# Key biases split and moved on other engines, and 22 tiles of maxima ahead of the first score

**Trace summary.** How to read it: one execution, slowest core, us unless ns; L and a number is a source line. 1 busy time by engine, 2 the same in 40 slices (tenths; PEclk the granted TensorE clock), 3 DMA queues, 4 the chain that set the end, 5 groups by cost and what they waited for, 6 DMA issues and landing times.

```text
span 789.3 us, 17626 instructions
## 1 busy us (share of the span) xinstructions
PE 753.4 (95%) x6286; PEld 224.7 (28%) x6289; DVE 650.3 (82%) x702; ACT 645.2 (82%) x1265; POOL 218.9 (28%) x344
## 2 busy tenths in 40 slices
PE   8499999999999999999999999999999999999996
PEld 3012222232222223332232223233232223222334
DVE  6688999789898888889888988889898988989214
ACT  4016999899988998889988998899988898888972
POOL 3300211063131432354123341354014220313032
PEclk9569999999999999999999999999999999999999
DMA  3626000034334000124344000124334000100000
GB/s 127 137 43 152 3 3 3 18 76 94 68 65 99 4 1 5 30 51 91 77 82 101 3 3 3 31 45 90 73 65 103 2 4 4 30 4 3 4 27 15
DMA packets 29512, 36.20 MB, mean 46 GB/s; under 512 B 8081, under 2 KB 18193, under 8 KB 29425
## 3 DMA queue, kind: packets, MB, share of 16 engines
q1 hardware_dynamic: 29424, 35.08, 20.5%
HBM read 18.94 MB, written 16.12 MB: 44 GB/s over the span
## 4 chain that ended last, share of the span: by engine, by line
PE 80%; DVE 11%; issue 3%; ACT 3%; DMA 2%; SPq 0%; DVEq 0%; POOLq 0%; POOL 0%; ACTq 0%
PE pv_bank L513 29%; PE score_bank L476 28%; DVE neg_max L971 9%; PE score_bank L522 7%; PE score_bank L683 4%; PE row_bank L495 3%; ACT probs L815 2%; PE score_bank L606 2%; PE pv_bank L616 1%; PE score_bank L664 1%; DMA stacked_max<-max_row 1%; PE score_bank L573 1%; DVE stats L852 1%; PE pv_bank L712 0%; PE score_bank L646 0%
## 5 line engine op out<-in xcount | busy, mean ns | idle before, releaser
L971 DVE TENSOR_REDUCE neg_max<-row_bank 128x1 f32<-128x1024 f32 x512 | 606.6, 1218 | 89.6 <-PE row_bank L495 85.4
L815 ACT ACTIVATE probs<-score_bank 128x512 f32<-128x512 f32 x1024 | 551.4, 597 | 71.2 <-issue 50.5
L495 PE MATMUL row_bank<-k_op,q_op 51*128 51x512 bf16 x1024 | 318.6, 391 | 16.9 <-DMA k_op<-stacked_kb 8.2
L476 PE MATMUL score_bank<-q_op,k_op 54*128 54x512 bf16 x1024 | 311.3, 382 | 6.9 <-ACT probs L815 4.7
L513 PE MATMUL pv_bank<-probs,v_cur 128*32 128x256 f32 (+1 forms) x2776 | 291.2, 491 | 0.9
L476 PEld LDWEIGHTS score_bank<-q_op,k_op 54*128 54x128 bf16 x1024 | 66.9, 93 | 291.7 <-ACT probs L815 254.8
L513 PEld LDWEIGHTS pv_bank<-probs,v_cur 128*32 128x32 f32 x2776 | 54.7, 108 | 130.1 <-issue 79.4
L1044 POOL CAST max_parts<-neg_max 128x16 bf16<-128x16 f32 x32 | 6.3, 198 | 257.7 <-DVE neg_max L971 257.7
L495 PEld LDWEIGHTS row_bank<-k_op,q_op 51*128 51x128 bf16 x1024 | 64.7, 94 | 44.2 <-DVE neg_max L971 33.2
L1085 POOL TENSOR_TENSOR pre_ln<-y_raw,x_b 128x128 f32<-128x128 f32 x28 | 12.9, 461 | 116.2 <-ACT y_raw L795 116.2
L764 ACT ACTIVATE max_row<-pv_bank 128x128 bf16<-128x128 f32 x32 | 9.1, 283 | 31.2 <-PE pv_bank L578 31.2
(11 more groups left out here) (134 smaller groups left out, 428.4 us busy)
## 6 DMA issues: line engine op xcount, KB each, us to landing
k_op<-stacked_k SPq DMA_DIRECT2D x32, 192.0 KB
q_op<-stacked_q SPq DMA_DIRECT2D x30, 192.0 KB
stacked_q<-q_parts SPq DMA_DIRECT2D x15, 192.0 KB, 2.3
stacked_k<-k_parts SPq DMA_DIRECT2D x15, 192.0 KB, 3.0
xT<-x_t SPq DMA_DIRECT2D x4, 512.0 KB, 6.3
resid_in<-x SPq DMA_DIRECT2D x8, 256.0 KB, 3.0
stacked_q<-q_parts SPq DMA_DIRECT2D x15, 128.0 KB, 2.7
stacked_k<-k_parts SPq DMA_DIRECT2D x15, 128.0 KB, 3.1
```

Source lines behind the costliest of these rows:

```text
L476: nc.tensor.matmul(bank[:], k_op[rows, 2 * g + pair, c * P:(c + 1) * P], q_op[rows, 2 * g + pair, qh * HALF:(qh + 1) * HALF], start=True, ...
L495: mm = nc.tensor.matmul(half_of(bank, kh), q_op[r:r + KB, 2 * g + pair, q0:q0 + P], half_of(k_op[r:r + KB, 2 * g + pair], kh), start=True, ...
L815: nc.scalar.activation(probs[:, c % PROBS_RING, hh, :], bank[:], ACT.Exp).then_inc(S["score_read"], 1)
L971: nc.vector.tensor_reduce(neg_max[:, unit % 2, hh, t:t + 1], bank[:], AX_X, ALU.max, negate=True).then_inc(S["row_read"], 1)
```

**Timings so far.**

| what | value |
|---|---|
| time, median of 3 runs | 789.56 us (789.11 to 790.7) |
| profiled execution: its own time | 791.15 us |
| profiled execution: span in the profile | 789.3 us |
| TensorE busy | 753.4 us (95%) |
| VectorE busy | 650.3 us (82%) |
| ScalarE busy | 645.2 us (82%) |
| GpSimd busy | 218.9 us (28%) |
| VectorE's split of the key biases ends at | 21.33 us |
| GpSimd's split of the second half of the queries | 21.78 to 25.73 us |
| first product for a maximum starts at | 27.20 us |
| first product for a score starts at | 54.94 us |

**Computes.**

```python
q = split(x @ Wq.T + bq); k = split(x @ Wk.T + bk); v = split(x @ Wv.T + bv)
q_stp = q @ Wqs.T + bqs
k3 = k @ Wks.T + bks
v3 = v @ Wvs.T + bvs
cross_kv = jnp.cross(k3, v3, axis=-1)
scores = (einsum('bhqd,bhkd->bhqk', q, k) + einsum('bhqc,bhkc->bhqk', q_stp, cross_kv)) * temp
out = einsum('bhqk,bhkd->bhqd', softmax(scores), v)      # heads merged, then @ Wo.T + bo
x = layernorm(x + out)
x = layernorm(x + relu(x @ W1 + b1) @ W2 + b2)
```

**Change tried.** The product for the key biases is made between the second and the third of the four key products. Its result is split on GpSimd by a new job (`split_kb`), with its own semaphore and a scratch in `v3v`, and no longer on VectorE. Its store and the load for the first group are started by ScalarE (`store_kb_first`, `load_kb_first`); the loads of the other groups stay with SyncE. VectorE's small preparations come ahead of the keys, and the values' products and copies ahead of the first stores in the list. The opening has 11 steps of two tiles in place of 10. The three warming products ahead of the turned maxima are gone, and of the ten behind them two are left, which now stand ahead of tiles 20 and 21.

```diff
--- before.py
+++ after.py
@@ -26,7 +26,7 @@
 KS = KB + 3
 
 
-FIRST_WARMING, WHILE_SPLIT, WARMING, KEEPING_WARM, WHILE_NORM = 8, 3, 10, 4, 8
+FIRST_WARMING, WARMING, KEEPING_WARM, WHILE_NORM = 8, 2, 4, 8
 C3 = 3 * H
 CR = 64 + C3
 VW = 32
@@ -176,12 +179,12 @@
            (4, 8): [("k", 3)], (4, 10): [("split", 1)], (4, 12): [("kbias", 0)], (4, 13): [("split", 2)],
            (4, 15): [("store", 0), ("store_kb", 0)], (5, 2): [("v", 0)], (5, 6): [("v", 1)], (5, 12): [("store", 1)],
            (6, 12): [("store", 2)], (7, 12): [("store", 3)]}
-PROJECT_FIRST = [("q", 0), ("ac", 0), ("split_first", (0, 0)), ("prepare", 0), ("bd", 0), ("ac", 1), ("bd", 1), ("k", 0),
-                 ("k", 1), ("k", 2), ("k", 3), ("kbias", 0), ("split_first", (1, 0)), ("split_first", (1, 1)),
-                 ("split_first", (2, 0)), ("prepare_late", 0), ("q", 1), ("split_late", 0), ("store_part", (0, 0)),
-                 ("load_part", (0, 0)), ("store_part", (1, 0)), ("store_part", (1, 1)), ("store_kb", 0), ("load_part", (1, None)),
-                 ("load_kb", 0), ("store_part", (0, 1)), ("store", 1), ("load_late", 0), ("load", 1), ("load_kb", 1),
-                 ("v", 0), ("v", 1), ("stage_v", 0), ("stage_v", 1), ("stage_v", 2), ("stage_v", 3)]
+PROJECT_FIRST = [("q", 0), ("ac", 0), ("split_first", (0, 0)), ("prepare", 0), ("bd", 0), ("ac", 1), ("bd", 1), ("prepare_late", 0),
+                 ("k", 0), ("k", 1), ("kbias", 0), ("k", 2), ("k", 3), ("split_first", (1, 0)), ("split_first", (1, 1)),
+                 ("split_kb", 0), ("q", 1), ("split_late", 0), ("v", 0), ("v", 1), ("store_part", (0, 0)),
+                 ("load_part", (0, 0)), ("store_part", (1, 0)), ("store_part", (1, 1)), ("store_kb_first", 0), ("load_part", (1, None)),
+                 ("load_kb_first", 0), ("store_part", (0, 1)), ("store", 1), ("load_late", 0), ("load", 1), ("load_kb", 1),
+                 ("stage_v", 0), ("stage_v", 1), ("stage_v", 2), ("stage_v", 3)]
 
 
 class Step:
@@ -260,9 +263,8 @@
 def opening_steps():
     steps = [Step(jobs=[("weights", 0), ("x_load", 0)] + PROJECT_FIRST)]
     for step in range(OPENING_STEPS):
-        chain = [("max_split", 0), ("warm", WHILE_SPLIT), ("max_rows", 0)] if step == TILES else []
+        chain = [("max_split", 0), ("max_rows", 0)] if step == TILES else [("warm_on", WARMING)] if step == TILES + 1 else []
         steps.append(Step(maxima=max_tiles(2 * step, 2 * step + 2), jobs=chain))
-    steps[-1].jobs.append(("warm_on", WARMING))
     for g in (2, 3):
         steps[-1].jobs += [("store", g), ("load", g), ("load_kb", g)]
     return steps
@@ -485,7 +487,8 @@
                         qh, g = divmod(unit % UNITS, GROUPS)
                         if t == 0 and hh == 1:
 
-                            wait(pe, group_loaded[g], seg.after(f"loaded{g}", ("load_kb", g)) if unit >= UNITS
+                            wait(pe, group_loaded[g], seg.after("loaded0", ("load_kb_first", 0)) if seg.opening and unit == 0
+                                 else seg.after(f"loaded{g}", ("load_kb", g)) if unit >= UNITS
                                  or unit < 2 else seg.after(f"loaded{g}", ("load_kb", g - GROUPS)))
                             if unit == GROUPS and seg is first:
                                 pe.wait_ge(S["late_loaded"], 32)
@@ -558,7 +561,8 @@
                         by_columns(bank[:, 0:KQ], P, wqs_s[0:CR, :], cross[0:CR, cols], start=False)\
                             .then_inc(S["score_filled"], 1)
                     elif kind == "kbias":
-
+                        if seg.opening:
+                            pe.wait_ge(S["row_read"], seg.after("row", ("bd", 1)))
                         bank = score_slot((kind, i))
                         for half in range(2):
                             mm = nc.tensor.matmul(bank[KB_AT * half:KB_AT * half + H, :], bqs_s[0:CR, :],
@@ -758,6 +762,19 @@
                                 rows = slice(KB_AT * half, KB_AT * half + H)
                                 last = nc.scalar.activation(val[2][rows], bank[rows, :], ACT.Identity)
                             last.then_inc(S["score_read"], 1)
+                    elif kind == "store_kb_first":
+                        act.wait_ge(S["kb_split"], seg.after("kb_split", ("split_kb", 0)))
+                        alone(act)
+                        for half in range(2):
+                            act.dma_start(stacked_kb[:, :, half * HALF:(half + 1) * HALF],
+                                          parts[2][KB_AT * half:KB_AT * half + H]).then_inc(S["kb_stored"], 16)
+                    elif kind == "load_kb_first":
+                        act.wait_ge(S["kb_stored"], seg.after("kb_stored", ("store_kb_first", 0)))
+                        alone(act)
+                        act.wait_ge(S["cleared"], 3)
+                        for j in range(2):
+                            act.dma_start(k_op[64 * j + KM:64 * j + KB, 0:2, :],
+                                          stacked_kb[j:GH:2].rearrange("h r t -> r h t")).then_inc(group_loaded[0], 16)
                     elif kind == "max_rows":
                         wait(act, S["max_turned"], seg.after("turned", (kind, i)))
                         wait(act, S["max_stored"], seg.after("max_stored", (kind, i)) - 16)
@@ -886,10 +903,9 @@
                     elif kind == "split_first":
 
                         which, half = i
-                        rows = KB_ROWS if which == 2 else P
                         cols = slice(HALF * half, HALF * (half + 1))
-                        v, part, r = val[which][:, cols], parts[which][:, :, cols], rest[0:rows, cols]
-                        source = (("q", half), ("k", 2 * half + 1), ("kbias", 0))[which]
+                        v, part, r = val[which][:, cols], parts[which][:, :, cols], rest[:, cols]
+                        source = (("q", half), ("k", 2 * half + 1))[which]
                         dve.wait_ge(S["score_read"], seg.after("score", source))
                         wait(dve, S["parts_split"], seg.after("split", (kind, i)) - 1)
                         then(nc.vector.tensor_copy(part[:, 0, :], v))
@@ -1021,13 +1037,22 @@
                         then(nc.gpsimd.tensor_copy(part[0:rows, 1, :], r))
                         nc.gpsimd.tensor_tensor(part[0:rows, 2, :], r, part[0:rows, 1, :],
                                                 ALU.subtract).then_inc(S["parts_split"], 1)
+                    elif kind == "split_kb":
+
+                        v, part, r = val[2], parts[2], v3v[0:KB_ROWS, 0:HALF]
+                        pool.wait_ge(S["score_read"], seg.after("score", ("kbias", 0)))
+                        alone(pool)
+                        then(nc.gpsimd.tensor_copy(part[:, 0, :], v[:]))
+                        then(nc.gpsimd.tensor_tensor(r, v[:], part[:, 0, :], ALU.subtract))
+                        then(nc.gpsimd.tensor_copy(part[:, 1, :], r))
+                        nc.gpsimd.tensor_tensor(part[:, 2, :], r, part[:, 1, :], ALU.subtract).then_inc(S["kb_split"], 1)
                     elif kind == "split_late":
 
                         v, r = half_of(val[0], 1), half_of(rest, 1)
                         part = [parts[0][:, n, HALF:TOK] for n in range(3)]
                         pool.wait_ge(S["score_read"], seg.after("score", ("q", 1)))
                         alone(pool)
-                        pool.wait_ge(S["parts_split"], seg.after("split", ("split_first", (2, 0))))
+                        pool.wait_ge(S["parts_split"], seg.after("split", ("split_first", (1, 1))))
                         alone(pool)
                         then(nc.gpsimd.tensor_copy(part[0], v))
                         then(nc.gpsimd.tensor_tensor(r, v, part[0], ALU.subtract))
@@ -1167,8 +1192,7 @@
                                 sp.dma_start(stacked[op][rows, slots, :], part).then_inc(group_stored[i], 16)
                     elif kind == "store_kb":
 
-                        sp.wait_ge(S["parts_split"], seg.after("split", ("split_first", (2, 0)) if seg.opening
-                                                               else ("split", 2)))
+                        sp.wait_ge(S["parts_split"], seg.after("split", ("split", 2)))
                         alone(sp)
                         for g in range(GROUPS):
                             wait(sp, group_loaded[g], seg.after(f"loaded{g}", ("load_kb", g - GROUPS)))
@@ -1218,7 +1242,8 @@
                                 .then_inc(to, 16)
                     elif kind == "load_kb":
 
-                        sp.wait_ge(S["kb_stored"], seg.after("kb_stored", ("store_kb", min(i, 0))))
+                        stored = ("store_kb_first", 0) if seg.opening else ("store_kb", min(i, 0))
+                        sp.wait_ge(S["kb_stored"], seg.after("kb_stored", stored))
                         alone(sp)
                         g = i % GROUPS
                         for j in range(2):
```

(9 more changed lines are left out.)

**After the run.** The edit hardly moved the run time (+0.48%).

The changed kernel takes 792.49 us in the median of 17 runs (791.34 to 797.3). The kernel before, run beside it, takes 790.59 us (788.71 to 791.98). The ratio is 1.0048, with a 95% interval of 1.003 to 1.0066: slower. The median hides two groups: ten of the 17 runs lie between 791.34 and 794.04 us, with a granted clock of TensorE of 0.974 or 0.975 on average over the run; the other seven lie between 796.76 and 797.3 us, with 0.966 or 0.967. The mean of all is 794.06 us, against 790.26 us before. The profiled execution is one of the ten (792.35 us, span 790.6 us).

The account below looks back on a forecast made before the run. The opening was taken as bound by a chain of loads, then VectorE, later TensorE. Gains of 1.3 us (0.6 included) and 0.8 us made 2.1 us, less 0.5 us for the clock: 788.0 us, range 786.0 to 790.5.

Parts of the forecast that it names:

- The biases' store could start near 19.7 us, 1.7 us earlier: Opening: with the key biases split on GpSimd from about 15.7 us, their store could start 1.7 us earlier.
- The split of the keys' second half moves back by 0.2 us: Opening, VectorE: the split of the keys' second half was to come 0.2 us later.
- That load becomes the bound, and I count only 0.6 us gained: Opening: the keys' own load, started at 22.79 us before, becomes the bound, leaving a gain of 0.6 us.
- The first score at 53.6 us: End of the opening: by VectorE's pace the first score comes 1.3 us earlier than 54.94 us, 0.6 us included.
- The 0.9 us for the missing warming ahead of the turned maxima: End of the opening: without the warming products the turn of the maxima comes about 0.9 us earlier.
- Eight steps lose two tiles, I count 0.8 us: Batch: eight steps lose two tiles, four products of about 0.22 us and part of a VectorE wait, gaining 0.8 us.
- The new order should keep TensorE busy, its margins are about 0.1 us: TensorE's clock: the new order should leave TensorE no idling, with margins about 0.1 us; 0.5 us was taken off.
- The strongest way to the other side: First scores: a gap keeps TensorE at 1.2 GHz; with a clashing load 791.3 us; slower had a chance of 0.14.

**Why the prediction was wrong.**

The prediction was 788.0 us, 1.6 us under the 789.56 us known then; measured was 1.9 us slower in the median (792.49 against 790.59) and 3.8 us in the mean (794.06 against 790.26).

Two steps failed. One said that the new order keeps TensorE busy, and took 0.5 us off for its clock; the other said that with the biases split on GpSimd, VectorE's split of the keys moves back by only 0.2 us.

The main cause is TensorE's clock: with eleven warming products gone and a new wait of 1.35 us behind the first score, it rose from 1.2 to 2.4 GHz 9 us later than before in the profiled execution, and by its mean later still in seven of the 17 runs. What shows it are two kernels with 22 tiles and the key biases as before, which differ in the warming alone. With only the tiles and the fewer warming products, the key biases left as they were, the kernel took 794.87 us in the median against 790.08 (mean 793.45 against 790.11, runs from 789.69 to 796.13). With the same 22 tiles and all thirteen warming products it took 790.41 us against 789.75, every run with a mean clock of 0.979 or 0.98. That the new wait has a share in the late rise is argued, since no run removed it alone; nor was the full warming tried in the changed kernel itself.

The second cause is that GpSimd and VectorE held each other up in the split, so that VectorE's split of the keys' second half took 4.37 us instead of 2.34: with the key biases' part alone the kernel took 792.07 us against 790.08, and with their split put back on VectorE 791.01. How large the mutual hold-up is by itself is less certain than the 1.1 us between these two: the delay of the first product, 1.44 us, had shrunk to 0.74 us by the first score, and the rest of the 2.0 us was not traced to an operation.

The shares of the 3.8 us follow from the runs. The seven runs near 797 us lie 4.9 us above the mean of the other ten (796.94 against 792.04); 7 / 17 of that is 2.0 us, the part of the late clock. The ten lie 1.8 us above the kernel before, which is what the biases' part alone costs in its mean (791.99 against 790.11, 1.9 us). The median of these ten is 791.70 us, only 1.1 us above the median before; the median of all 17 is the ninth of the ten, so its 1.9 us hold some of both causes. If the parts add up, the tiles and the fewer warming products come out even in these ten. The best four runs of the tiles and warming alone say the same, with 789.69 to 790.65 us at a mean clock of 0.975, that of the ten. In that kernel's profiled execution the first score came 0.8 us earlier, counted from the input (46.01 against 46.77 us); such a gain is given back at 1.2 GHz.

Over the eight profiled executions the loss follows the moment of the rise. Between the first score and ScalarE's copy of the second unit's maxima lies the same work, less two tiles where 22 stand ahead; from that copy to the end it is 711.5 to 713.2 us in all of them (712.9 before, 713.2 with the biases' part alone, 712.3 with the change). The times are from the start of each execution, and the input arrived at 7.47 to 8.28 us.

| kernel | first score, us | clock rises, us | copy of the second unit's maxima, us | from score to copy, us |
|---|---|---|---|---|
| before | 54.94 | 53.7 | 76.42 | 21.5 |
| biases' part alone | 55.68 | 54.2 | 77.17 | 21.5 |
| the same, split on VectorE | 55.21 | 53.6 | 76.70 | 21.5 |
| 22 tiles, all warming | 55.57 | 54.1 | 77.29 | 21.7 |
| 20 tiles, two warming | 52.88 | 56.2 | 75.80 | 22.9 |
| the change | 54.45 | 62.7 | 78.35 | 23.9 |
| 22 tiles, two warming | 54.05 | 67.5 | 80.34 | 26.3 |
| the change, three warming back | 56.41 | 74.9 | 84.74 | 28.3 |

The rise is worked out from the mean clock of a window of one us in which it lies. Each us of 1.2 GHz behind the first score costs 0.3 to 0.4 us (8.2 us of it cost 2.4, 18.5 us cost 6.8). The seven runs of the changed kernel near 797 us were not profiled. Their mean clock of 0.966 instead of 0.975 means about 790 x 0.009 / 0.5 = 14 us more at 1.2 GHz, and 14 x 0.37 = 5.2 us is near their distance of 4.9 us from the others; that they are late rises is worked out, not seen. Seen is one such case, with three warming products back: a mean clock of 0.967, 798.78 us, and the rise at 74.9 us.

Point by point:

- "The biases' store could start near 19.7 us, 1.7 us earlier": right. It started at 19.98 us in the changed kernel and 20.63 us where only this part was made; before at 21.41 us.
- "The split of the keys' second half moves back by 0.2 us": this step failed. It began 0.15 us late and took 4.37 us instead of 2.34, since its two-input operations went from 0.69 to 1.53 us beside GpSimd. GpSimd's casts took 1.05 and 0.88 us as well, where its casts of the queries took 0.61 us with VectorE idle. I had priced GpSimd's work and left its neighbour at the old price. The Trainium skill, "SBUF — State Buffer", section "SBUF: two separate sides", says that a VectorE operation with two inputs in SBUF and a GpSimd operation that reads SBUF exclude each other for a whole instruction; the trace agrees with that for the subtractions (1.53 against 0.69 us, and the end 0.55 us behind that of GpSimd's operation).
- "That load becomes the bound, and I count only 0.6 us gained": the bound was named rightly, the size had the wrong sign. The keys' load started at 24.67 us instead of 22.79 and, beside that of the biases, the first product came at 28.64 us: 1.44 us lost. With the split on VectorE 0.69 us were still lost, 0.94 us counted from the input: the biases took 4.1 us from the start of their store on ScalarE's queue to the start of their load, against 2.95 us on SyncE's.
- "The first score at 53.6 us": 54.45 us, in an execution whose input came 0.7 us early; counted from the input it was 0.2 us later than before, not 1.3 us earlier. The 0.9 us for the missing warming ahead of the turned maxima was right: with the tiles and the warming alone the turn came 41.40 us behind the input, before 42.29 us. In the changed kernel it came at 42.38 us, since the first product was 1.46 us late where I had it 0.6 us early.
- "Eight steps lose two tiles, I count 0.8 us": they gained nothing. With the clock up in time, 22 tiles took 21.7 us from the first score to the copy, and 20 tiles 21.5.
- "The new order should keep TensorE busy, its margins are about 0.1 us": this step failed as well. I followed TensorE only to the first score. The gap came just behind it: the first product for a maximum in the batch waits for VectorE to read all rows of the opening, tile 21 as well, which took until 56.38 us. That wait is in the code (a count from the batch's own start), and I had counted two banks instead. Counting the banks across that border might shorten the wait by about 1.1 us; it was not tried. The strongest way to the other side, a gap that keeps TensorE at 1.2 GHz through the first scores, was the right mechanism. I gave the clock 0.5 us and slower a chance of 0.14, though a clock of 0.50 for 20 us of work with gaps of 0.26 us stood in the trace.

The Trainium skill, "TensorE: Matmul & The Clock Gate", section "A second HAM failure mode: psum-queue depth-cycling", describes a kernel whose clock moves between the two levels because TensorE idles shortly and often as it cycles through its PSUM banks. The trace of this case agrees in part: in the opening TensorE alternates between two row banks with 0.26 us of idle in every 2.42 us, and is granted 0.50 from 28 to 49 us. But at 2.4 GHz a single wait of 2.29 us for a bank did not lower it.

**What to carry to other kernels.**

Warming products that end at a stage's first critical product may be what raises the clock: before they are cut, follow TensorE's order well past that product, to the next wait for a bank or for a count that starts anew at a stage's border, and take the rise of the clock as uncertain if any gap is left before it. A step moved to GpSimd is not free for VectorE: price both, wherever an operation of VectorE with two inputs runs beside it. Look at all runs and their mean clocks, not at the median alone; here the median moved by 1.9 us and the mean by 3.8, and with the tiles and the fewer warming products alone the best four runs were as fast as the kernel before.

**What the runs showed of the hardware.**

- The moment at which TensorE's clock rises was not the same from kernel to kernel or run to run: in the kernel before TensorE was busy from 49.5 us and rose at 53.7 us, in the changed kernel it was busy from 56.4 us and rose at 62.7 us, and with the tiles and less warming alone from 56.0 us, rising at 67.5 us in the profiled execution. In all three TensorE was busy from the first of these moments to the second. Between runs of one and the same kernel the time then differs by up to 6.4 us (789.69 to 796.13 us).
- Waits of 1.34 and 1.35 us at 1.2 GHz stood ahead of the last two rises, while one of 2.29 us at 2.4 GHz left the clock at 1.00 (22 tiles, all warming).
- VectorE's f32 subtraction of two 128x512 tiles took 0.69 us alone and 1.53 us beside a GpSimd subtraction of 1.15 us that had begun just before, and ended 0.55 us behind it; the cast from f32 to bfloat16 0.43 us alone and 0.50 to 0.72 us beside it.
- From the start of the biases' store to the start of the load that waits for it, it took 4.1 us on ScalarE's queue with SyncE's load of the keys started beside it (21.32 and 21.36 us), 3.7 us on ScalarE's queue ahead of that load, and 2.95 us on SyncE's queue (21.41 to 24.36) before. Which share is the queue's and which its neighbours' is not shown.
